# Two recurrent layers with experts: first attention laid out by channels, small experts in a loop of their own, second layer's normalisation placed between its projections

## The edit

The first attention holds spectra by channels (128 partitions) with 512 tokens along the row. The norm of a head is a matmul with a constant 128x128 f32 matrix `heads`, its inverse root is exp(-0.5 ln n) on ScalarE, and the running sum is a scan on VectorE. The products enter the projection as its stationary operand, with signs folded into three copies of the weights `cw`; nothing is transposed. The experts' 16 chunks run behind it in a loop of their own (but for two), in two sets of banks; silu is read from PSUM and takes the place of a copy, a sigmoid and a product. In the second layer the first half of the tokens is normalised, then the projections of two sequences are made, and the second half's normalisation, transposes and router stand between these and the other two. The router's two f16 halves become one matmul of 16 columns. The final additions are all VectorE's, in six pieces in place of five.

```diff
-FINAL = ((0, 4), (4, 8), (8, 12), (12, 14), (14, 16))
-POOL_FINAL = (0, 1)
+FINAL = ((0, 4), (4, 8), (8, 12), (12, 14), (14, 15), (15, 16))
...
-            with pool.Fori(0, NSEQ) as b:
-                link.enter(b, TPS)
-                prefix(b)
-                for j in range(TPS):
...
-                    g.tensor_tensor(zb[:, j, NH:P], zb[:, j, NH:P], zb[:, j, P + NH:D],
-                                    ALU.subtract).then_inc(s_pool_link, 1)
...
-                    g.tensor_tensor(zb[:, j, P + NH:D], uv[:, j, 0, NH:P], uv[:, j, 1, NH:P],
-                                    ALU.add).then_inc(s_z_ready, 1)
+            def crossed(b):
+                pool.wait_ge(s_cross_made, b + 1)
+                u, w = prods[b % 2][2:4]
+                g.tensor_tensor(u, u, w, ALU.add).then_inc(s_cross_ready, 1)
...
             def router(layer, k0):
                 for t in range(NT):
+                    dst = bank[k0][:, t * 2 * E:(t + 1) * 2 * E]
                     for k in range(KC):
-                        last = split_mm(bank[k0][:, t * E:(t + 1) * E], tok(t, k, xTh), tok(t, k, xTl),
-                                        rwh[:, layer, k, :], rwl[:, layer, k, :], k == 0, k == KC - 1)
+                        mm(dst, tok(t, k, xTh), rwp[:, layer, k, :], start=(k == 0), stop=False)
+                        last = mm(dst[:, 0:E], tok(t, k, xTl), rwh[:, layer, k, :], start=False, stop=(k == KC - 1))
...
+            def spectra(b):
+                for c in range(2 * KC):
+                    if b > 0:
+                        pe.wait_ge(s_spectra, (b - 1) * 2 + c // KC + 1)
+                    at = (c + KC) % (2 * KC) * P
                     for k in range(KC):
-                        last = split_mm(bank[4 + j][:, :], tok(t, k, xTh), tok(t, k, xTl),
-                                        wp0[:, 0, k, :], wp0[:, 1, k, :], k == 0, k == KC - 1)
+                        last = split_mm(bank[c][:, :], wp0[:, 0, k, at:at + P], wp0[:, 1, k, at:at + P],
+                                        xTh[:, k, bass.ts(b, SEQ)], xTl[:, k, bass.ts(b, SEQ)], k == 0, k == KC - 1)
                     last.then_inc(s_proj_ready, 1)
...
+            def norms(b, w):
+                pe.wait_ge(s_summed, b * 2 + w + 1)
+                mm(bank[4 + w][:, :], heads[:, :], sqs[2 * w], start=True, stop=True).then_inc(s_norms_ready, 1)
+
+            def attend(b, h):
+                pe.wait_ge(s_z_made, b + 1)
...
+                for j in (2 * h, 2 * h + 1):
+                    dst = bank[6 + h][:, (j % 2) * D:(j % 2 + 1) * D]
+                    for m in range(3):
+                        if m == 2:
+                            pe.wait_ge(s_cross_ready, b + 1)
+                        last = mm(dst, prods[b % 2][m][:, j * P:(j + 1) * P], cw[:, m, :], start=(m == 0), stop=(m == 2))
                 last.then_inc(s_s0_ready, 1)
...
-            for i in range(CHUNKS + LEAD + 1):
-                n = i - LEAD
...
-                if 0 <= n < CHUNKS:
-                    up(n)
-                if i < NT:
-                    cumulate(i // TPS, i % TPS)
-                if 2 <= i <= NT + 1:
-                    turn(i - 2)
-                if 3 <= i <= NT + 2:
-                    project(i - 3)
...
-                if 0 < n:
-                    gate_up(n - 1)
-                if n >= C0 + 2 and n % C0 in (2, 3):
-                    down(n // C0 - 1, n % C0 - 2)
+            spectra(0)
...
+            norms(0, 0)
+            norms(0, 1)
+            for b in range(1, NSEQ):
+                spectra(b)
+                if b == 1:
+                    turn_gates()
+                norms(b, 0)
+                attend(b - 1, 0)
+                norms(b, 1)
+                attend(b - 1, 1)
...
+            up(0)
+            up(1)
+            attend(NSEQ - 1, 0)
+            attend(NSEQ - 1, 1)
...
+            for n in range(2, CHUNKS):
+                up(n)
+                if n > C0 and n % C0 in (1, 2):
+                    down(n // C0 - 1, n % C0 - 1)
             for h in range(2):
                 down(NSEQ - 1, h)
...
-            for h in range(2):
-                transpose_xn(1, h)
-            pe.wait_ge(s_xT_lo, 2 * NT + free["xT_lo"])
-            router(1, 4)
+            transpose_xn(1, 0)
...
             project1(0, 0)
             project1(0, 1)
+            turn_s(0, 0)
+            project1(1, 0)
+            turn_s(0, 1)
+            project1(1, 1)
+            turn_s(1, 0)
...
+            transpose_xn(1, 1)
+            pe.wait_ge(s_xT_lo, 2 * NT + free["xT_lo"])
+            router(1, 4)
+            pe.wait_ge(s_lg_set, 2)
+            project1(2, 0)
...
+            def norm_factors(b, w):
+                act.wait_ge(s_norms_ready, b * 2 + w + 1)
+                fn(rn[w], bank[4 + w][:, :], ACT.Ln).then_inc(s_log_made, 1)
+                act.wait_ge(s_log_made, b * 2 + w + 1)
+                fn(rn[w], rn[w], ACT.Exp, scale=-0.5).then_inc(s_rn_ready, 1)
...
+            def gate_in(n):
+                act.wait_ge(s_up_ready, 2 * n + 1)
+                fn(silub[:, n % C0, :], bank[n % 2][:, :], ACT.Silu).then_inc(s_silu_ready, 1)
...
+            def summed(b, w):
+                dve.wait_ge(s_squares, b * 2 * KC + 2 * w + 2)
+                v.tensor_tensor(sqs[2 * w], sqs[2 * w], sqs[2 * w + 1], ALU.add).then_inc(s_summed, 1)
+
+            def scaled(b, w):
+                dve.wait_ge(s_rn_ready, b * 2 + w + 1)
+                for c in range(KC):
+                    ins = v.tensor_tensor((kvn, aq)[w][c], bank[2 * w + c][:, :], rn[w], ALU.mult)
+                ins.then_inc(s_spectra, 1)
+
+            def cumulated(b):
+                dve.wait_ge(s_spectra, b * 2 + 1)
+                for c in range(KC):
+                    ins = v.tensor_tensor_scan(kvn[c], ones[:, 0:1].to_broadcast([P, SEQ]), kvn[c], 0.0,
+                                               ALU.mult, ALU.add)
+                ins.then_inc(s_dve_link, 1)
+
+            def products(b):
...
+                u = prods[b % 2]
+                v.tensor_tensor(u[2], aq[0], kvn[1], ALU.mult)
+                v.tensor_tensor(u[3], aq[1], kvn[0], ALU.mult).then_inc(s_cross_made, 1)
+                v.tensor_tensor(u[0], aq[0], kvn[0], ALU.mult)
+                v.tensor_tensor(u[1], aq[1], kvn[1], ALU.mult).then_inc(s_z_made, 1)
...
+            for b in range(NSEQ):
+                summed(b, 0)
+                summed(b, 1)
+                if b == 0:
+                    gates()
+                scaled(b, 0)
+                cumulated(b)
+                scaled(b, 1)
...
+                products(b)
...
+            def inner(n):
+                dve.wait_ge(s_silu_ready, n + 1)
+                dve.wait_ge(s_up_ready, 2 * n + 2)
+                v.tensor_tensor(h0[:, n % C0, :], silub[:, n % C0, :], bank[2 + n % 2][:, :],
+                                ALU.mult).then_inc(s_h_made, 1)
+
+            def gated(n):
...
+                v.tensor_tensor(hg[b % 2][:, c, :], h0[:, c, :], bank[4 + n % 2][:, :],
+                                ALU.mult).then_inc(s_hg_ready, 1)
...
+            attention(0, 0)
+            scales(1, 1)
+            for t in range(HT, HT + TPS):
+                normalise(t)
+            attention(0, 1)
+            for t in range(HT + TPS, NT):
+                normalise(t)
+            attention(1, 0)
+            attention(1, 1)
+            for t in range(HT, NT):
                 low(1, t)
             logits(1, 4)
             top2(1)
...
-            shared_out(3, 0, True)
-            shared_out(3, 1, True)
-            final(2)
-            shared_out(3, 2, True)
-            shared_out(3, 3, True)
-            final(3)
-            final(4)
+            for c in range(TPS):
+                shared_out(3, c, True)
+                if c < TPS - 1:
+                    final(c)
+            for n in range(3, len(FINAL)):
+                final(n)
```

More of the change, by code:

```diff
@@ L115, in build @@
         xn = toks[0]
-        aq = toks[0]
-        kvn = toks[1]
+        sqs, kvn, aq = ([big[0][:, (2 * m + c) * SEQ:(2 * m + c + 1) * SEQ] for c in range(n)]
+                        for m, n in ((0, 4), (2, 2), (3, 2)))
+        prods = [[big[1][:, (4 * q + m) * SEQ:(4 * q + m + 1) * SEQ] for m in range(4)] for q in range(2)]
         ffn = toks[2]
@@ L177, in build @@
         rwf = sb("rwf", [P, 2, KC, E], F32)
-        rwh = sb("rwh", [P, 2, KC, E], F16)
-        rwl = sb("rwl", [P, 2, KC, E], F16)
+        rwp = sb("rwp", [P, 2, KC, 2 * E], F16)
+        rwh, rwl = (rwp[:, :, :, h * E:(h + 1) * E] for h in range(2))
         ident = sb("ident", [P, P], F32)
@@ L274, in build @@
         s_squares = sem("squares")
[L275 to L279, removed]
+        s_summed = sem("summed")
+        s_norms_ready = sem("norms_ready")
+        s_log_made = sem("log_made")
+        s_rn_ready = sem("rn_ready")
+        s_spectra = sem("spectra")
+        s_z_made = sem("z_made")
+        s_cross_made = sem("cross_made")
```

(137 more changed lines are left out.)

421 lines of the change are left out of this document (107 added, 314 removed).

## The computation

```python
# layer 0, attention: 16 heads of 16 channels, spectra by an FFT in each head
qf, kvf = fft(q), fft(kv)                 # along the 16 channels of a head
qf, kvf = qf / norm(qf), kvf / norm(kvf)  # the norm of each head's spectrum
kvf = cumsum(kvf, axis=1)                 # along the sequence
s = ifft(qf * kvf).real @ W_o.T
# layer 0, experts: E=8, FF=64, two of a token's eight, weighted by softmax of the two scores
h = silu(x @ w1[e]) * (x @ w3[e]);  y += score * (h @ w2[e])
# layer 1, attention: projections q, k, v, g with biases
s = q * cumsum(k * v, axis=1) * sigmoid(g)
# layer 1, experts: E=8, hidden 1024, at most 320 tokens each, a low-rank branch, and a shared expert for all tokens
```

## Baseline

| | before |
|---|---|
| median of 3 runs | 585.09 us |
| the profiled execution's own time | 581.4 us |
| its span | 579.6 us |
| TensorE busy | 500.6 us, 86% of the span |
| VectorE busy | 380.5 us, 66% |
| ScalarE busy | 313.4 us, 54% |
| GpSimd busy | 197.8 us, 34% |
| chain that ended last, by engine | TensorE 53%, VectorE 22%, ScalarE 12%, issue 11% |
| mean granted TensorE clock | 0.942 |

### One profiled run, no edit

How to read it: one execution, slowest core, us unless ns; L and a number is a source line. 1 busy time by engine, 2 the same in 40 slices (tenths; PEclk the granted TensorE clock), 3 DMA queues, 4 the chain that set the end, 5 groups by cost and what they waited for, 6 DMA issues and landing times.

```text
span 579.6 us, 10473 instructions
## 1 busy us (share of the span) xinstructions
PE 500.6 (86%) x3647; PEld 351.2 (61%) x3652; DVE 380.5 (66%) x758; ACT 313.4 (54%) x594; POOL 197.8 (34%) x194
## 2 busy tenths in 40 slices
PE   1687568997327999999999999999999999999992
PEld 1542245663224544485676877778787878787762
DVE  4759978886996678835535747474747474656456
ACT  2444444665622535809446657574839392929290
POOL 3021043439653140006003171717071715050625
PEclk9989879997655999999999999999999999999998
DMA  8910000004022004013502171707081717070344
GB/s 253 292 61 0 0 0 2 1 2 145 1 72 74 1 0 144 3 36 93 182 0 83 53 177 37 195 19 210 21 208 27 201 34 191 2 191 1 44 148 145
DMA packets 38773, 48.51 MB, mean 84 GB/s; under 512 B 6390, under 2 KB 34294, under 8 KB 38706
## 3 DMA queue, kind: packets, MB, share of 16 engines
q1 hardware_dynamic: 29988, 37.25, 19.9%
q0 software_dynamic: 7920, 10.74, 10.0%
q10 hardware_dynamic: 832, 0.08, 0.1%
HBM read 37.06 MB, written 12.19 MB: 85 GB/s over the span
## 4 chain that ended last, share of the span: by engine, by line
PE 53%; DVE 22%; ACT 12%; issue 11%; DMA 1%; ACTq 0%; SPq 0%; DVEq 0%
PE bank L649 14%; PE bank L651 14%; PE bank L650 14%; ACT hh L1164 4%; ACT big L986 3%; DVE early L1300 2%; ACT work L1163 2%; DVE big L1310 2%; DVE big L1229 2%; DVE stt L1208 2%; PE bank L746 1%; DVE xTl L1235 1%; DVE early L1538 1%; PE bank L920 1%; DVE early L1356 1%
## 5 line engine op out<-in xcount | busy, mean ns | idle before, releaser
L1163 ACT ACTIVATE work<-bank,b 128x320 f32<-128x320 f32 (+1 forms) x160 | 93.1, 582 | 126.5 <-PE bank L651 121.9
L1503 DVE TENSOR_TENSOR hl<-work,hh 128x320 f16<-128x320 f32 (+1 forms) x160 | 85.3, 533 | 67.7 <-ACT hh L1164 67.6
L649 PE MATMUL bank<-big,hh 128*128 128x256 f16 x448 | 122.2, 273 | 0.9 <-DVE big L1529 0.3
L651 PE MATMUL bank<-big,hl 128*128 128x256 f16 x448 | 122.1, 272 | 0.0
L650 PE MATMUL bank<-big,hh 128*128 128x256 f16 x448 | 122.0, 272 | 0.0
L620 POOL DMA_INDIRECT acc_rows<-ybuf,row x40 | 68.2, 1704 | 133.9 <-DVE ybuf L1582 128.8
L1164 ACT ACTIVATE hh<-bank,b 128x320 f16<-128x320 f32 (+1 forms) x160 | 93.2, 582 | 0.0
L649 PE MATMUL bank<-early,big 128*128 128x320 f16 x256 | 76.5, 299 | 0.7 <-DVE early L1519 0.7
L651 PE MATMUL bank<-early,big 128*128 128x320 f16 x256 | 76.5, 299 | 0.0
L650 PE MATMUL bank<-early,big 128*128 128x320 f16 x256 | 76.5, 299 | 0.0
L609 POOL DMA_INDIRECT early<-xs_rows,idx x40 | 38.6, 966 | 97.8 <-DVE ws L1557 50.4
(11 more groups left out here) (220 smaller groups left out, 1051.0 us busy)
## 6 DMA issues: line engine op xcount, KB each, us to landing
stA<-in_w SPq DMA_DIRECT2D x8, 1024.0 KB, 4.9
stB<-in_w SPq DMA_DIRECT2D x8, 1024.0 KB, 5.9
x<-in_x SPq DMA_DIRECT2D x4, 512.0 KB, 6.4
stB<-in_sw SPq DMA_DIRECT2D x2, 1024.0 KB, 6.3
stA<-in_sw SPq DMA_DIRECT2D x2, 1024.0 KB, 6.4
xs_rows<-early SPq DMA_DIRECT2D x4, 512.0 KB, 2.9
big<-acc_rows SPq DMA_DIRECT2D x4, 512.0 KB, 5.7
acc_rows<-big SPq DMA_DIRECT2D x3, 512.0 KB, 3.3
```

The costliest lines, as they stand in the source:

```text
L649: mm(dst, lh, rh, start=start, stop=False)
L651: return mm(dst, ll, rh, start=False, stop=stop)
L1163: fn(hf[u % 3][:, 0:cols], src[:, 0:cols], ACT.Gelu, bias=bias, scale=1.0 / WS)
L1503: ins = v.tensor_tensor(hl[:, u, col0:col0 + cols], hf[u % 3][:, 0:cols], hh[:, u, col0:col0 + cols], ALU.subtract)
```

## Measured

The kernel now needs 4.7% less time.

In ten runs of each, the kernel takes 553.78 us (median, 553.16 to 557.85) after the change and 582.54 us (577.79 to 585.33) before it. The ratio is 0.953, 95% interval 0.949 to 0.957: faster by 4.7%, 28.8 us. The profiled execution took 552.45 us of its own, its span is 550.4.

The account below looks back on a forecast made before the run. From about 230 us TensorE has hardly a gap, so earlier losses move the end one for one. Gains of 25 (first layer), 5 (second layer) and 1 or 2 (end) make 31 to 33 of 585 us: 552 us, 538 to 568.

Parts of the forecast that it names:

- the first layer: First attention and small experts: stage ends near 128 us instead of 153, 25 us gained.
- the second layer's new order: Second layer, projections before the other half's transposes and router: 5 us gained after some 15 are given back.
- the end: Last additions, with GpSimd no longer sharing them: 1 or 2 us gained.
- the start of the second layer: Second layer's first projection starts about 10 us after the experts instead of 30.
- the pace of the experts' loop: Small experts: fourteen chunks, each 1.5 us of TensorE and 1.4 of VectorE, take 22 us.
- The attention's round: First attention, per sequence: TensorE 12.1 us, VectorE 9.5; round follows TensorE, about 13 us with its waits.
- The allowance for the clock: First attention and experts' stage: 3 or 4 us added for a clock below full.
- The way to slower: First attention: TensorE at half clock, a round costs 24 us, time about 598 us; slower by over 2% given 0.02.

Follow-up runs that it names:

- two more runs: Kernel after with GpSimd's additions for the first three sequences cut to one column of 256: 557.98 us with the experts' old arithmetic, 550.04 us with the new.

## Looking back

### Why the prediction was right, and where its terms were not

The forecast was 552 us in a range of 538 to 568, and the kernel took 553.78. The way was forecast rightly: the first layer gives most, the second layer's new order little, the end a little. The closeness is in part luck. The forecast was a gain of 31 to 33 us from 585, and the measured gain is 28.8 from 582.54; and of its terms the start of the second layer, the pace of the experts' loop and the end were mis-sized, in opposite ways.

**Main cause.** By the two traces the first layer, up to the last product of the small experts, gained 22.5 of the 29.2 us of span; the forecast had 25. The largest part that runs show is the shorter arithmetic of the small experts, two VectorE passes a chunk fewer: with the old arithmetic put back, the rest of the change took 569.56 us, 15.8 above the kernel after, and its last expert product ended only 3.1 us ahead of the kernel before. The forecast had this arithmetic in its sum, as 1.4 us of VectorE a chunk, and gave it no price of its own. By two more runs about half of the 15.8 (7.9) stands only when GpSimd's additions run beside it: a product of two SBUF tiles then takes up to 2.44 us instead of 0.42, and the granted clock over 118 to 138 us was 0.77 instead of 0.87. Everything but that arithmetic brought 12.5 us (569.56 against 582.09). The end and the second layer's order were worth 4.7 and 1.6 of them by runs that undid each alone, which leaves about 6 for the attention by channels with the experts in their own loop; that is a subtraction, and right only if the parts add up. They do not quite: the shorter arithmetic put alone into the kernel before brought 7.7 us (574.44 against 582.09), with two table loads saved in that number, and not 15.8. There VectorE stood 8.0 us for x, which GpSimd had not yet added up, having its part of the attention first. How the 6 us split between the channels and the loop of its own was not tried.

**The attention's round.** The forecast counted 12.1 us of TensorE for a sequence and a round of about 13, the first sequence through at 61, with a weight split that it placed before the products, and all up to the loop's start near 103. The attention's last result was copied out at 102.3, so the end was met to a microsecond, but by terms that cancelled. VectorE's last product of the four sequences:

```profile
52.92 1.76 DVE L1233 TENSOR_TENSOR big<-big 128x512 f32<-128x512 f32 x1
54.60 3.01 DVE L1283 SCALAR_TENSOR_TENSOR wus<-big 98x2304 f16<-98x2304 f32 x1
...
67.48 1.76 DVE L1233 TENSOR_TENSOR big<-big 128x512 f32<-128x512 f32 x1
69.17 2.81 DVE L1286 SCALAR_TENSOR_TENSOR wa<-stA,wa 128x2048 f16<-128x2048 f32 x1
...
82.38 1.76 DVE L1233 TENSOR_TENSOR big<-big 128x512 f32<-128x512 f32 x1
...
94.45 1.75 DVE L1233 TENSOR_TENSOR big<-big 128x512 f32<-128x512 f32 x1
```

The first sequence's products were done at 54.7, and the split stood behind them (57.6). The rounds from there were 14.6, 14.9 and 12.1 us, together 2.5 over three times 13: the two long ones begin with a weight split of VectorE, of 3.0 and 2.8 us, and the short one has none. All of them hold the product beside GpSimd's sum, which took 1.76 us instead of 0.70. From the last product to the copy it was 6.1 us more, where the forecast left 3.

**The experts' loop.** Forecast: 14 chunks in 22 us, each 1.5 of TensorE and 1.4 of VectorE, and 3 or 4 us more for the clock. They took 27.9 (102.39 to 130.25), at full clock. The term that was mis-sized is the pace, 2.0 us a chunk instead of 1.6. It took the larger of two engines' work, but neither engine was full: TensorE was busy 23.4 us and VectorE 19.6. VectorE stood 6.8 us behind the loop's first chunk for ScalarE's silu, which waited for the matmul ahead of it. That the way back through two sets of banks and each engine's fixed order sets the pace is a reading of these waits; no run had more banks or another order. The allowance for the clock, which was not needed here, hid most of it.

**The second layer.** Forecast: the first projection 10 us behind the experts instead of 30, some 15 of that given back, 5 gained. By the traces 14.3 were given back (beyond the first layer's gain the kernel was 16.0 us ahead at the first projection and 1.7 at the end of the shared expert's first pass), as forecast. The term that was mis-sized is the start: it came 14.0 us behind the experts, not 10. One part of the difference is a pass over 128x8 values that took 1.42 us beside GpSimd's addition and 0.17 without; with these additions left out the start came after 12.8 us. With the old order put back the kernel was 1.6 us slower, no clear difference, though its first projection started 17.8 us later. What gave it back is what the forecast named: the other half's transposes and router between the projections, a late VectorE (TensorE stood 5.0 us instead of 1.65 before the shared expert, 0.8 of it because VectorE met GpSimd's work on positions), and the clock, 0.52 in the first 4.9 us behind that stop.

**The end.** Forecast: 1 or 2 us, without a working. With the old end put back the kernel was 4.7 us slower. In the traces the larger part, 3.2 us, is VectorE's passes over 512 columns of f32, which took 1.78 and 2.71 us beside GpSimd's and 0.61 and 0.69 alone. The other, 2.4 us, is the stores, which queue behind GpSimd's late piece.

**The way to slower**, a TensorE held at half clock by waiting on each sequence's norms, came for the first sequence alone: after a wait of 3.4 us TensorE's next matmuls took 0.43 us in place of 0.215, and the clock was 0.79 from 44 to 50 us. From 52 us to the attention's end it was 1.00. The next sequence's spectra and the last one's projections lie in the later waits; that they are what kept the clock up was not tested.

The Trainium skill's GPSIMD Engine Reference, section "Key points", says that GpSimd shares its SBUF interfaces with VectorE and that this touches VectorE's instructions with two SBUF inputs or in a two-port mode. The traces agree: 0.42 us became up to 2.44 for a product of two SBUF tiles, and 0.69 stayed 0.69 where one operand lay in PSUM. The Trainium skill's page SBUF — State Buffer, section "SBUF: two separate sides", calls the shared ports an exclusive lock held for a whole instruction. That fits the slowed products, which ended 0.28 us behind the end of an addition of 2.34 to 2.40 us; no run here shows the lock itself.

### What to carry to other kernels

Ask of every engine that a change relieves what it will wait for next: the same shorter arithmetic was worth 7.7 us where VectorE then stood for another engine's additions, and 15.8 in the new order. When work moves in time, look for GpSimd's passes that it will now meet. Where VectorE's pass on the path has to run beside them, an operand in PSUM kept it at its own time (0.69 us, against 0.42 for two SBUF tiles alone and up to 2.44 beside an addition). An earlier start of a stage is worth only what its last piece shows: 17.8 us at the first projection were 1.6 at the end. And where stores leave in a fixed order, give none of the last pieces to the slower engine.

### What the runs showed of the hardware that had not been expected

- A VectorE product of two SBUF tiles (128x512, bf16) took 0.42 us alone and up to 2.44 beside a GpSimd addition of 128x1024 f32, and then ended 0.28 us behind that addition; even a VectorE pass over 128x8 values took 1.42 instead of 0.17. GpSimd is slowed too: the same 128x256 sum took 0.72 us alone and 2.76 beside VectorE's weight split.
- A VectorE product with one operand in PSUM took 0.69 us in all the experts' loop of the kernel after, also where an addition ran beside it.
- TensorE's granted clock fell with a stop of 5.0 us before the shared expert: 0.52 in the next 4.9 us in the kernel after, near the lower of its two levels, 1.2 GHz, and 0.65 in both kernels without the additions, where the first matmul behind the stop still had its usual 0.38 us and those behind it 0.63. A stop of 1.65 us at the same place (the second layer's old order) left the clock at 1.00.
- A store of 256 KB landed in 2.2 us with little ahead of it on the queue and in 4.1 behind larger stores.
